# Entry of the first batch merged into the first attention block, with the normalisation ahead of the second batch split in two

**Trace summary.** The page is one execution under the profiler, slowest core; times in us unless marked ns, Lnnn a source line. Parts: engine busy times, 40 slices in busy tenths (PEclk is TensorE's granted clock), DMA queues, the critical chain, the costliest instruction groups (busy, mean ns, idle before and its releaser), DMA issues. The chain is left out here.

```text
span 3276.2 us, 51309 instructions
## 1 busy us (share of the span) xinstructions
PE 3071.9 (94%) x18400; PEld 2490.4 (76%) x18400; DVE 2132.6 (65%) x5251; ACT 1574.8 (48%) x2551; POOL 76.1 (2%) x156
## 2 busy tenths in 40 slices
PE   5999999999998999989969999999999989998898
PEld 4999999987787444468769999999878774444687
DVE  4677777776765677552647777777767656774535
ACT  3555555563223466642335555555532325766322
POOL 0000000000001111000000000000000010110000
PEclk9999999999999699989989999999999996999899
DMA  1000000011321000022210000000124200000321
GB/s 55 20 20 19 13 16 19 20 59 58 100 81 38 1 1 1 1 94 72 83 33 21 20 19 19 19 19 20 49 61 110 80 25 1 1 1 1 103 68 55
DMA packets 119017, 122.60 MB, mean 37 GB/s; under 512 B 24640, under 2 KB 82752, under 8 KB 118848
## 3 DMA queue, kind: packets, MB, share of 16 engines
q1 hardware_dynamic: 118848, 120.39, 12.2%
HBM read 103.59 MB, written 16.78 MB: 37 GB/s over the span
## 5 line engine op out<-in xcount | busy, mean ns | idle before, releaser
L686 PE MATMUL heads0b_fill<-heads0b_w,xT_hi 128*128 128x384 f32 x1024 | 265.8, 340 | 10.8 <-DVE heads0b_w L919 10.8
L686 PE MATMUL heads0a_fill<-heads0a_w,xT_hi 128*128 128x384 f32 x1024 | 265.7, 340 | 5.9 <-DVE heads0a_w L919 5.9
L725 PEld LDWEIGHTS heads0a_agg_ps<-heads0a_vn,heads0a_attn 128*128 128x128 f32 x2048 | 244.8, 193 | 14.8 <-DVE heads0a_attn L962 5.5
L725 PE MATMUL heads0a_agg_ps<-heads0a_vn,heads0a_attn 128*128 128x128 f32 x2048 | 251.0, 277 | 5.2 <-DVE heads0a_attn L962 2.9
L725 PEld LDWEIGHTS heads0b_agg_ps<-heads0b_vn,heads0b_attn 128*128 128x128 f32 x2048 | 243.1, 191 | 16.5 <-DVE heads0b_attn L962 7.3
L725 PE MATMUL heads0b_agg_ps<-heads0b_vn,heads0b_attn 128*128 128x128 f32 x2048 | 249.6, 276 | 6.2 <-DVE heads0b_attn L962 4.0
L962 DVE TENSOR_TENSOR heads0b_attn<-heads0b_aff 128x1024 f32<-128x1024 f32 x128 | 156.7, 1224 | 112.3 <-PE heads0b_agg_ps L725 67.1
L962 DVE TENSOR_TENSOR heads0a_attn<-heads0a_aff 128x1024 f32<-128x1024 f32 x128 | 156.7, 1224 | 112.2 <-PE heads0a_agg_ps L725 67.1
L686 PEld LDWEIGHTS heads0b_fill<-heads0b_w,xT_hi 128*128 128x128 f32 x1024 | 184.5, 190 | 12.4 <-DVE heads0b_w L919 11.1
L686 PEld LDWEIGHTS heads0a_fill<-heads0a_w,xT_hi 128*128 128x128 f32 x1024 | 184.3, 189 | 7.6 <-DVE heads0a_w L919 6.3
L686 PE MATMUL heads0b_fill<-heads0b_w,xT_lo 128*128 128x384 f32 x512 | 172.5, 337 | 0.0
(11 more groups left out here) (526 smaller groups left out, 7286.2 us busy)
## 6 DMA issues: line engine op xcount, KB each, us to landing
heads0a_w_raw<-in_Wkv SPq DMA_DIRECT2D x15, 384.0 KB, 4.2
heads0b_w_raw<-in_Wkv SPq DMA_DIRECT2D x15, 384.0 KB, 4.2
gu0a_raw_gu<-in_gu_words SPq DMA_DIRECT2D x11, 512.0 KB, 4.6
gu0b_raw_gu<-in_gu_words SPq DMA_DIRECT2D x11, 512.0 KB, 4.5
out0a_wo_raw<-in_Wo SPq DMA_DIRECT2D x16, 256.0 KB, 4.4
out0b_wo_raw<-in_Wo SPq DMA_DIRECT2D x16, 256.0 KB, 4.1
heads0a_w_raw<-in_Wqg SPq DMA_DIRECT2D x15, 256.0 KB, 3.5
heads0b_w_raw<-in_Wqg SPq DMA_DIRECT2D x15, 256.0 KB, 3.5
```

The source lines that it names most:

```text
L686: mm = pe.matmul(out, xT[x][:, k, j * P:(j + 1) * P], w[y][:, k, :], start=(k == 0 and (x, y) == PAIRS[0]), stop=(k == KD - 1 and (x, y) = ...
L725: mm = pe.matmul(agg_ps[:, t, :], attn[j % 2][:, t * P:(t + 1) * P], vn[e][:, j, :], start=(j == 0 and t % HALF == 0), stop=(j == NT - 1), ...
```

**Starting point.**

| what | before |
| --- | --- |
| median of 3 runs | 3299.53 us (3289.2 to 3310.75) |
| profiled execution, its own time | 3277.98 us |
| its span in the profile | 3276.2 us |
| PE busy | 3071.9 us (94%) |
| DVE busy | 2132.6 us (65%) |
| ACT busy | 1574.8 us (48%) |
| mean granted clock of PE | 0.955 |

**Task.**

```python
x = x + _layernorm(_L0_attn_ref(_layernorm(x), Wqg, Wkv, Wo, ls_iaw, ls_hws))
x = x + _layernorm(_L0_ffn_ref(_layernorm(x), ...))
x = x + _layernorm(_L1_attn_ref(_layernorm(x), ...))
x = x + _layernorm(_L1_ffn_ref(_layernorm(x), ...))

def _L0_attn_ref(tokens, Wqg, Wkv, Wo, ls_iaw, ls_hws):
    queries, gates = split(tokens @ Wqg)      # 16 heads of 64 + 128
    keys, values = split(tokens @ Wkv)
    queries, keys, values = l2norm(queries), l2norm(keys), l2norm(values)
    sim = einsum('bhid,bhjd->bhij', queries, keys)
    r = 1.0 / (exp(ls_iaw) + 1.0)
    attn = square(relu(1.0 - r * (1.0 - sim)))
    out = tanh_norm(attn @ values) * tanh(silu(gates)) * exp(ls_hws)
    return out @ Wo
```

**Patch.** Constants and the entry of batch 0 become pieces that are called inside the block of layer 0, for batch 0 only. All eight token tiles have buffers of their own, and four PSUM tiles take the transposes. The transfers of the tokens stand behind only two small constant loads. On ScalarE and VectorE the split of head 0's weights comes after two token tiles, and the projections of tiles 0 to 3 stand between the transposes of the two halves. For both batches, `squares(0, 0, 0)` comes after the fourth projected tile (for batch 1 it came after the fifth) and `weights_lo(1)` after `split_qk(0, 1)`. In `EnterAhead` the statistics are issued behind tiles 0 and 3 and the rest of the moments behind tiles 1 and 4 (before: all behind tiles 0 and 5), and the second half's normalisations and transposes one tile earlier.

```diff
+    def statistics(self, dve, half):
+        link = Chain(dve, self.s_dve)
+        link.body(self.links)
+        for t in range(half * NT // 2, (half + 1) * NT // 2):
+            dve.wait_ge(self.s_load[t], 16)
+            link.mark(dve.bn_stats(self.stats[:, t, :], self.x[t % self.SLOTS][:]))
+        self.links += link.count
...
     def sync(sp):
         sp.sem_inc(s_wraw, 48)
+        if first:
+            consts, enter = first
+            consts.sync(sp)
+            for t in range(4):
+                enter.load(sp, t)
+            enter.fetch(sp)
+            for t in range(4, NT):
+                enter.load(sp, t)
...
+            for t in range(HALF):
+                enter.transposes(pe, t)
+            for j in range(NT):
+                for t in {4: (4, 5), 5: (6,), 6: (7,)}.get(j, ()):
+                    enter.transposes(pe, t)
+                pe.wait_ge(enter.s_xt_lo, j + 1)
+                project(0, j, 0)
...
+            consts.scalar(act)
+            enter.hat(act, 0)
+            enter.hat(act, 1)
+            enter.xt_hi(act, 0)
+            enter.hat(act, 2)
+            enter.xt_hi(act, 1)
+            act.wait_ge(enter.s_prefetch, 48)
+            weights_hi(0)
+            enter.hat(act, 3)
+            enter.xt_hi(act, 2)
+            enter.xt_hi(act, 3)
+            for j in range(3):
+                read_projected(0, j, 0)
+            enter.hat(act, 4)
+            enter.hat(act, 5)
+            read_projected(0, 3, 0)
+            enter.xt_hi(act, 4)
+            enter.xt_hi(act, 5)
+            enter.hat(act, 6)
+            enter.hat(act, 7)
+            squares(0, 0, 0)
+            read_projected(0, 4, 0)
+            enter.xt_hi(act, 6)
+            read_projected(0, 5, 0)
+            enter.xt_hi(act, 7)
+            read_projected(0, 6, 0)
+            read_projected(0, 7, 0)
...
+            enter.statistics(dve, 0)
+            enter.moments(dve, 0)
+            consts.vector(dve)
+            scalars(0, 0)
+            enter.xt_lo(dve, 0)
+            enter.xt_lo(dve, 1)
+            weights_lo(0)
+            enter.xt_lo(dve, 2)
+            enter.xt_lo(dve, 3)
+            enter.statistics(dve, 1)
+            enter.moments(dve, 1)
+            for t in range(HALF, NT):
+                enter.xt_lo(dve, t)
...
         norms(0, 0, 0)
         split_qk(0, 0)
         values(0, 0, 0)
         norms(0, 0, 1)
+        split_qk(0, 1)
         weights_lo(1)
-        split_qk(0, 1)
...
+    TRANSPOSED = {2: (0, 1), 3: (2, 3), 5: (4, 5), 6: (6, 7)}
...
-        for i in {1: (0, 1), 2: (2, 3), 5: (4, 5), 6: (6, 7)}.get(t, ()):
+        for i in {1: (0, 1), 2: (2, 3), 4: (4, 5), 5: (6, 7)}.get(t, ()):
             self.e.hat(act, i)
...
-        if t == 0:
-            self.e.moments(dve, 0)
-        if t == 5:
-            self.e.moments(dve, 1)
+        if t in (0, 3):
+            self.e.statistics(dve, t // 3)
+        if t in (1, 4):
+            self.e.moments(dve, t // 3)
```

More of the change, by code:

```diff
@@ L176, in copy_scaled, with constants @@
     return dve.tensor_scalar(out, in_, 1.0, None, ALU.mult)
-def constants(nc, st, K):
+Constants = namedtuple("Constants", "sync gpsimd scalar vector s_ident")
+def constants(st, K):
     s_fill, s_ident, s_scal, s_e, s_fillm = (st.sem(n) for n in ("fill", "ident", "scal", "e", "fillm"))
     raw = st.sb("raw", [P, 2, H0])
[L183 to L220, removed]
@@ new lines, in sync, with gpsimd @@
+    def sync(sp):
+        for j, name in enumerate(("ls_iaw", "ls_hws")):
+            sp.dma_start(raw[:, j, :], K[name].rearrange("(o h) -> o h", o=1).to_broadcast([P, H0])).then_inc(s_scal, 16)
+    def gpsimd(pool):
+        pool.memset(K["ident"][:], 0.0).then_inc(s_fill, 1)
+        pool.wait_ge(s_fill, 1)
+        pool.affine_select(out=K["ident"][:], in_=K["ident"][:], compare_op=ALU.not_equal, fill=1.0,
+                           base=0, pattern=[[-1, P]], channel_multiplier=1).then_inc(s_ident, 1)
+        for name, sign in (("mask_q", 1), ("mask_k", -1)):
+            m = K[name]
+            pool.memset(m[:], 0.0).then_inc(s_fillm, 1)
+            pool.wait_ge(s_fillm, 1 if sign == 1 else 3)
+            pool.affine_select(out=m[:], in_=m[:], compare_op=ALU.is_ge, fill=-1.0e30, base=0,
+                               pattern=[[-sign, P]], channel_multiplier=sign).then_inc(s_fillm, 1)
@@ new lines, in scalar, with vector @@
+    def scalar(act):
+        act.wait_ge(s_scal, 32)
+        act.activation(K["scal"][:, 0:2, :], raw[:], ACT.Exp).then_inc(s_e, 1)
+    def vector(dve):
+        dve.wait_ge(s_ident, 1)
+        dve.tensor_copy(K["ident_r"][:], K["ident"][:])
+        dve.tensor_copy(K["ident_b"][:], K["ident"][:])
+        dve.wait_ge(s_fillm, 4)
+        dve.wait_ge(s_e, 1)
+        link = Chain(dve, s_fill)
+        link.body(1)
+        link(dve.tensor_scalar(K["scal"][:, 2, :], K["scal"][:, 0, :], 1.0, None, ALU.add))
+        link(dve.reciprocal(K["scal"][:, 0, :], K["scal"][:, 2, :]))
+        link(dve.tensor_scalar(K["scal"][:, 2, :], K["scal"][:, 0, :], -1.0, 1.0, ALU.mult, ALU.add))
@@ L223, with __init__ @@
+    return Constants(sync, gpsimd, scalar, vector, s_ident)
 class EnterTokens:
-    SLOTS = 6
-    def __init__(self, st, mem, tr_ps, K, x_in, prefetch=()):
+    def __init__(self, st, mem, tr_ps, K, x_in, prefetch=(), slots=6):
+        self.SLOTS = slots
         self.K, self.x_in, self.prefetch, self.tr_ps = K, x_in, prefetch, tr_ps
@@ L256, in moments @@
         cols = slice(half * NT // 2, (half + 1) * NT // 2)
-        for t in tiles:
-            dve.wait_ge(self.s_load[t], 16)
-            link.mark(dve.bn_stats(self.stats[:, t, :], self.x[t % self.SLOTS][:]))
         link.settle()
@@ L278, in transposes @@
         pe.wait_ge(self.s_hat, t + 1)
-        if t >= 2:
-            pe.wait_ge(self.s_xt_lo, t - 1)
+        if t >= len(self.tr_ps):
+            pe.wait_ge(self.s_xt_lo, t - len(self.tr_ps) + 1)
         for k in range(KD):
-            tr = pe.transpose(self.tr_ps[t % 2][:, k * P:(k + 1) * P], self.x[t % self.SLOTS][:, k * P:(k + 1) * P], self.K["ident"][:])
+            tr = pe.transpose(self.tr_ps[t % len(self.tr_ps)][:, k * P:(k + 1) * P], self.x[t % self.SLOTS][:, k * P:(k + 1) * P], self.K["ident"][:])
         tr.then_inc(self.s_tr, 1)
@@ L286, in xt_hi @@
         act.wait_ge(self.s_tr, t + 1)
-        act.activation(self.K["xT"][0][:, :, t * P:(t + 1) * P], self.tr_ps[t % 2][:].rearrange("p (k n) -> p k n", k=KD),
+        act.activation(self.K["xT"][0][:, :, t * P:(t + 1) * P], self.tr_ps[t % len(self.tr_ps)][:].rearrange("p (k n) -> p k n", k=KD),
                        ACT.Copy).then_inc(self.s_xt_hi, 1)
@@ L292, in xt_lo @@
         dve.wait_ge(self.s_xt_hi, t + 1)
-        dve.tensor_tensor(xT[1][:, :, dst], self.tr_ps[t % 2][:].rearrange("p (k n) -> p k n", k=KD),
+        dve.tensor_tensor(xT[1][:, :, dst], self.tr_ps[t % len(self.tr_ps)][:].rearrange("p (k n) -> p k n", k=KD),
                           xT[0][:, :, dst].bitcast(F32), ALU.subtract).then_inc(self.s_xt_lo, 1)
[L297 to L331, removed]
 Finish = namedtuple("Finish", "sync stored tensor split_hi scalar split_lo vector s_xt_lo s_lhs_lo order s_store")
@@ L594, in head_weights, with layer0_heads @@
             (w_raw[:, :, DK:DK + HW], wk[:, :, bass.ds(n * HW, HW)]))
-def layer0_heads(nc, st, mem, K, Wqg, Wkv, fill_ps, sim_ps, agg_ps, wo, out0):
+def layer0_heads(nc, st, mem, K, Wqg, Wkv, fill_ps, sim_ps, agg_ps, wo, out0, first=None):
     ident, ident_r, xT, scal, oT = K["ident"], K["ident_r"], K["xT"], K["scal"], K["oT"]
@@ L752, in turn @@
                 similar(n + 1, 1 - e, 1)
-        for j in range(NT):
-            project(0, j, 0)
+        if first:
+            consts, enter = first
+            pe.wait_ge(consts.s_ident, 1)
+            for t in range(HALF):
[5 more added lines that the diff above has]
+                project(0, j, 0)
+        else:
+            for j in range(NT):
+                project(0, j, 0)
         transposes_qk(0, 0, NT)
@@ L883, in turn @@
                 affinity(n + 1, 1 - e, 1)
[L885 to L889, removed]
+        if first:
+            consts, enter = first
+            consts.scalar(act)
[25 more added lines that the diff above has]
+            read_projected(0, 7, 0)
+        else:
+            weights_hi(0)
+            for j in range(NT):
+                read_projected(0, j, 0)
+                if j == HALF - 1:
+                    squares(0, 0, 0)
         squares(0, 1, 0)
@@ L1022, in turn @@
             assert link.count == (LINKS_OUT if before else 0) + (LINKS_PREP if after else 0)
-        scalars(0, 0)
-        weights_lo(0)
+        if first:
+            consts, enter = first
+            enter.statistics(dve, 0)
[11 more added lines that the diff above has]
+                enter.xt_lo(dve, t)
+        else:
+            scalars(0, 0)
+            weights_lo(0)
         norms(0, 0, 0)
@@ L1476, in sync @@
         if t == -1:
```

(37 more changed lines are left out.)

**Forecast.** PE was taken to bound most of the kernel (busy 94%), leaving its gaps at each batch's entry: 15.9, 2.4 and 3 us sum to 21.3, off 3299.5 gives 3278 us, between 3260 and 3293.

**Outcome.** Change in run time: -0.68%.

The changed kernel takes 3270.32 us (median of 8 runs, 3259.3 to 3281.06); the kernel before, in 8 runs, 3288.65 us (3281.88 to 3310.75). The ratio is 0.9932, 95% interval 0.9911 to 0.9953, which is 22.4 us of 3288.65 (15.5 to 29.3); the two medians are 18.3 us apart, which lies within that. Its profiled execution took 3272.87 us, with a span of 3270.8 us at a mean granted clock of 0.952; the span of before was 3276.2 us at 0.955.

The account below looks back on a forecast made before the run.

Parts of the forecast that it names:

- the start of batch 0: Entry of batch 0, up to its first similarity matmul: a gain of 18.8 - 4.7 + 1.8 = 15.9 us.
- The first projection: Entry of batch 0: weights split behind two transposed tiles, first projection at about 19 us instead of 37.66, 18.8 us earlier.
- The loss behind it: Batch 0, first projection to first similarity matmul: 19 us instead of 14.3 through added VectorE and ScalarE work, 4.7 lost.
- The split of head 1's weights: Batch 0, chain on VectorE before the first similarity matmul: the weight split of 1.76 us leaves it.
- Batch 1's preparation: Same reordering for batch 1: 1.76 us by the weight split and about 0.6 by the earlier squares, 2.4 us gained.
- the earlier squares: Batch 1: squares issued earlier, a gain of about 0.6 us.
- The step that failed: Last product of batch 0: PE's wait of 5.41 us for statistics and moments shrinks to some 2 to 3, gaining 3.
- the tail behind it: Behind the last product of batch 0: the later tail waits for the last store as before.
- The way to the other side: Interrupted projections slow throughout, preparation's gain lost, moved statistics delay VectorE in the last product: about 3303 us; over 1% slower 0.02.
- Its other half: Last product of batch 0: the moved statistics delay VectorE; part of the case that ends at about 3303 us.

**Why the prediction was right, and where one of its steps was not.**

The forecast was a gain of 21.3 us, 0.65%, with 15.9 of it at the start of batch 0. The measured gain is 0.68% (0.47 to 0.89%), and a second comparison, of 10 runs of the changed kernel with 15 of before, gave 0.58% (0.39 to 0.77%). The forecast time of 3278 us was that gain taken off 3299.5, the median of three runs; taken off the 3288.65 of eight runs it is 3267, beside 3270.3 measured.

**The main cause.** In the changed kernel the first similarity matmul of batch 0 starts 15.25 us earlier (54.71 against 69.96 us), and a second profile of each kernel gave 15.08 (54.45 against 69.53). The lead is still 15.3 us when the last similarity matmul of batch 0's first attention starts (705.23 against 720.49; 14.5 in the second pair). With the entry of batch 0 merged and everything else as before it was 14.55 us, and that kernel was as far ahead of before in its timed runs (0.66%, 0.43 to 0.88%), so the merged entry is what made the kernel faster.

**Its size went by the steps that were forecast.** The first projection was put at about 19 us, 18.8 earlier, and came at 19.41, 18.25 earlier than before. The loss behind it was put at 4.7 us, because VectorE and ScalarE now have the second half's normalisation to do between the projections; from the first projection to the norms (VectorE's sums of squares, with which the chain to the similarity matmul begins) the kernel took 14.33 us before and 19.02 after, a loss of 4.69. The mechanism is the forecast one: the squares are done at 33.89 us, but on VectorE the norms stand behind the low part of the last token tile and start at 38.43. The split of head 1's weights leaves the chain: from the norms to the first similarity matmul 17.97 us became 16.28. 18.25 - 4.69 + 1.69 = 15.25, against 15.9 forecast. That the single terms agree so closely is partly luck: in the second pair of profiles they were 17.18 - 3.80 + 1.70 = 15.08.

**What the entry gained it from.** With all eight tiles put ahead of the weights again, in one block and with the early loads, the first similarity matmul came at 61.51 us: running the first projections beside the second half's normalisation is worth 6.80 us. With the constants in a stage of their own it came at 57.15: the early loads and the missing barrier are worth 2.44 us there and 3.35 at the first projection, not the 4.69 by which the loads leave earlier, since the first tile then takes 4.91 us to arrive in place of 2.72. With the old order of the weights' split the chain took 17.93 us in place of 16.28. These three sum to 10.9 of the 15.25 us; the rest, in which the second barrier lies, was not taken apart. Each of the three is known to about 1 us only: the first projections begin at the slow pace, their last slow matmul started between 1.74 and 3.98 us after the first in five profiles with the merged entry, and where the entry's order was that of the change the norms followed the first projection after 18.05 to 19.02 us.

**Batch 1's preparation** was forecast to gain 2.4 us from the new order, 1.76 by the weights' split and 0.6 by the earlier squares, and gained 3.0 in all (32.50 to 29.50 us from its first projection to its first similarity matmul). Not all of that is the order. With only the pieces ahead of batch 1 moved and the old order kept it took 31.70 us, because the projections left the slow pace earlier; that is 0.8 of the 3.0. The order is worth the other 2.2, close to the forecast, but its two parts were sized wrong and their sum is luck: the squares behind the fourth tile, where 2.1 us is one tile's projection, bring the norms forward by 1.9 us, and the weights' split gives only 0.3, since the second half's norms now wait 1.44 us for their squares:

```profile
1670.53 1.22 DVE L947 TENSOR_REDUCE heads0b_ss<-heads0b_sq 128x16 f32<-128x1024 f32 x1 [11.87 <-ACT heads0b_sq L779]
...
1678.92 1.22 DVE L947 TENSOR_REDUCE heads0b_ss<-heads0b_sq 128x16 f32<-128x1024 f32 x1 [1.44 <-ACT heads0b_sq L779]
```

**The step that failed** is the passage to batch 1: "one tile earlier and split in two they should leave a wait of some 2 to 3 us, a gain of 3". The last product of batch 0 took 75.85 us in place of 74.07, a loss of 1.78; on the kernel before, with that part alone, 75.82. Three things were missed. In the second half the wait of TensorE only went from 5.41 to 4.28 us: the statistics left it, but the rest of the moments (the variance and its reciprocal root), 2.8 us on VectorE (1624.52 to 1627.30), still stands right ahead of the normalisation that needs it. In the first half the same happened for the first time: the moments moved from behind tile 0, where TensorE had waits of 1.30 and 1.88 us, to behind tile 1 (1593.92 to 1596.70), and made one wait of 3.73. The waits in all went from 8.59 to 8.01 us. And behind each of the two waits TensorE's clock is at the lower of its two levels, 1.2 in place of 2.4 GHz, for part of the time: the windows of the changed kernel behind its two waits, and between them, show it (stretch, length, busy us and instructions of PE, PEld, DVE, ACT, POOL, granted clock, share of DMA, GB/s):

```profile
1597.50:1601.00 3.50, 3.43 (x13) 3.09 (x14) 2.09 (x3) 1.34 (x3) 0.00 (x0) 0.55 0.02 5
1601.00:1604.00 3.00, 3.00 (x15) 2.46 (x14) 2.47 (x13) 0.00 (x0) 0.00 (x0) 1.00 0.00 0
...
1628.00:1632.00 4.00, 3.84 (x15) 3.41 (x16) 2.42 (x6) 1.44 (x3) 0.00 (x0) 0.58 0.02 4
```

The kernel before kept the full clock through and behind its two short waits and paid once, behind the long one:

```profile
1599.00:1606.00 7.00, 3.93 (x17) 2.96 (x18) 5.76 (x19) 2.53 (x4) 0.00 (x0) 1.00 0.11 37
1606.00:1638.00 32.00, 31.91 (x148) 26.02 (x146) 24.97 (x69) 12.57 (x19) 0.00 (x0) 1.00 0.24 81
...
1643.70:1648.00 4.30, 4.23 (x17) 3.78 (x18) 2.74 (x8) 1.35 (x3) 0.00 (x0) 0.66 0.02 6
```

The rest of the account: the transposes of the last two tiles, 1.03 us, stood behind the last matmul of the product before and stand ahead of it now, so that they lengthen the product; the tail behind it did not shorten (11.70 and 11.66 us), as was forecast. -0.58 of waiting, +1.03 of transposes and the remaining +1.33 of TensorE's busy time make +1.78. Nearly all of the 1.33 can be counted behind the first wait: the eight transposes there took 1.62 us to the next matmul (1597.57 to 1599.19), where before, at the full clock, they took 1.12 (1605.78 to 1606.90), and the starts of the next three matmuls lie 0.57, 0.43 and 0.43 us apart in place of 0.23, together 1.25 us. The kernel with that part alone, started as late as before, had the same waits and the same product, so it comes with the moved pieces; no run kept the pieces and shortened the first wait. Against the 1.78 stand the 0.8 us that the same pieces gave back in batch 1's projections, so that the part cost about 1 us on its own (1.75 - 0.80 on the kernel before), where a gain of 3 was forecast.

The Trainium skill says in the page "TensorE: Matmul & The Clock Gate", section "HAM oscillation — how this bites in real kernels", that a long enough wait between groups of matmuls makes the next group start at the lower clock, and that this is paid again at each such wait. By that rule, the trace agrees: one such restart before, behind 5.41 us, and two after, behind 3.73 and 4.28, and none behind 1.30 and 1.88. The Trainium skill's page "Perfetto Trace Analysis", section "Optimizing Scalar/DVE Operations", says that breaking up instructions may let work finish sooner where ScalarE and VectorE are not saturated but cause bubbles on other engines. Here a group of instructions was parted, and the sum of the bubbles went from 8.59 to 8.01 us only, since the later piece was put right ahead of what waits for it.

**The sum.** The stages in which the change acts moved by -15.25 + 1.78 - 0.04 - 3.00 = -16.5 us, where 21.3 were forecast; the difference is the passage. Both comparisons of timed runs (15.5 to 29.3 us, and 12.8 to 25.3) hold 16.5. What lay beyond it in the timed runs is not shown to come from the change, so that their nearness to 21.3 is partly luck. The strongest disturbance seen is the second attention, with the same instructions in all kernels: it took from 306 to 322 us per batch with the old entry and from 308 to 317 with the new, at granted clocks from 0.84 to 0.91. The stretch between batch 0's first similarity matmul and its last product, without that attention, scatters too: it was 3.6 us shorter with the change in the first pair of profiles and 1.7 us longer in the second (1203.27 against 1201.57). Of the runs of the second comparison those with a mean granted clock of 0.955 or 0.956 took 3279.3 us before (three runs) and 3263.6 with the change (six), 15.7 us less; this is a comparison by selection and only supports the sum.

**The way to the other side**, projections at the slow pace throughout, did not come: the first projection ran at the pace of before (0.52 us for a matmul at first, 0.33 from 23.9 us on), and the gaps between the later projections, 0.97 us at most, did not bring the slow pace back. Its other half, a longer last product through the moved pieces, did come, but with 1.78 us it took little of the start's gain.

**What to carry to other kernels.**

Where a stage opens with work for which TensorE waits, look for the smallest part of it that lets the first matmuls go, and let the rest run beside them; a merged stage without such an order gained 8.45 us here in place of 15.25. Price the engines that share the interleaved work too, since they gave back 4.69 of the 18.25 us here. When work is moved so that a wait of TensorE ends sooner, list all waits along that stretch, what stands directly ahead of each, and the granted clock behind each: here two waits of 3.73 and 4.28 us cost more than one of 5.41 and two short ones. And compare two profiles stage by stage: the stages that the change doesn't touch say how far their difference is chance.

**What the runs showed of the hardware.**

- The second attention of one batch, about 2,040 matmuls, took between 305.9 and 321.6 us in the same kernel, at a mean granted clock of 0.91 and 0.84, although PE was busy for 93 to 94% of both stretches and never idle for longer than 0.75 us in either by the profile. What brings the lower level on there was not tried.
- In the first 4 us of the first projections a matmul of 128x384 took 0.52 us, and 0.33 later, while the granted clock is shown as 1.00 in both stretches: at the start of an execution that column doesn't show the slow pace. The spell's length differs between executions and kernels: the last slow matmul started from 1.74 to 5.60 us after the first.
- At batch 1's first projections, where the column does show it, the last slow matmul started 4.6 us after the first in the three profiles with the old pieces ahead of batch 1, and 2.7 to 3.1 us after it in the five with the new ones.
- Loads issued at the very start took longer: in the changed kernel the first token tile was used 4.91 us after its issue at 1.73 us, and with the constants in a stage of their own 2.72 us after an issue at 6.42.
